# Products between the batches of the first group, and block turns on VectorE in a two-layer graph kernel

## The diff under test

The stage ahead of the batches is shortened to its first blocks, and the rest of it is done between the batches of the first group: blocks of 256 rows in place of 512, four buffers, and the transposed `x` packed by the host so that a block is one contiguous read. TensorE makes the products of block b + 1 ahead of batch b and the means of block b + 3 between the high and low parts of batch b; VectorE does the halves in place of GpSimd. The loads of `x` for the first two groups are issued at the end of the first group in place of its start.

In layer two the sums are no longer copied by ScalarE and turned by TensorE. VectorE multiplies them by a row of inverse degrees (now stored and loaded back beside the norms), turns them in 32 by 32 blocks back into PSUM, and adds the residual, at batches 4, 7 and 10 of the next group. This leaves the blocks themselves in another order, so the residual is read from DRAM in runs of 32 elements by four transfers, and the result is written as it lies, 4 KB for a partition; the host puts it in order.

```diff
...
+    out_v = out.rearrange("(g p t) d -> g p (t d)", p=P, t=TILES)
+    x1_blocks = x1_dram.rearrange("(g c r) (f b i) -> g b r f c i", c=GW // SQ, r=SQ, b=P // SQ, i=SQ)
...
+        binary = h[:].rearrange("p t d -> p (t d)").bitcast(BF16).rearrange("p (s k e) -> p s k e", s=XTS, k=KD)
+        scaled = h[:].rearrange("p t d -> p (t d)").rearrange("p (f e) -> p f e", f=KD)
+        drow = hlo[:].bitcast(F32).rearrange("p t d -> p (t d)")[:, 0:GW]
+        halves = hlo[:].bitcast(F32).rearrange("p t d -> p (t d)").rearrange("p (s e) -> p s e", s=XTS)
+        xt_buf = xg[:].rearrange("p q t d -> p (q t d)").rearrange("p (s k e) -> p s k e", s=XTS, k=KD)
...
+        def mean_bank(c):
+            return ps[:, 6 + c % 2, 0:CH]
+
+        def xw_bank(c):
+            return ps[:, 4 + c % 2, :]
...
+            def load_xt(c):
+                sp.dma_start(xt_buf[:, c % XTS, :, :], x_t[bass.ds(c * P, P), :].rearrange("p (k e) -> p k e", k=KD)
+                             ).then_inc(xt_in[c % XTS], 16)
...
+            load_xt(0)
+            load_adj(0, 0)
+            load_xt(1)
+            load_xt(2)
+            load_adj(0, 1)
+            load_xt(3)
+            load_adj(0, 2)
+            for c in range(XTS, NB):
+                sp.wait_ge(binary_ready, c - XTS + 1)
+                load_xt(c)
+                if c > SLOTS:
+                    slot_free1(c - 1 - SLOTS)
+                load_adj(0, c - 1)
+
+            for k in range(NB - 1, K1):
                 slot_free1(k - SLOTS)
                 load_adj(k // NB, k % NB)
...
+            def store_xw(c):
                 act.wait_ge(xw_ready, c + 1)
...
+                nc.scalar.activation(xw[:, c * JB:(c + 1) * JB, 0:D],
+                                     xw_bank(c).rearrange("p (t d) -> p t d", d=D),
                                      ACT.Copy).then_inc(xw_stored, 1)
-                if c >= G - EARLY - 1 and c < G - 1:
-                    split_hi(0, c - G + EARLY + 1)
...
             def split1(g, b):
-                if g or b >= EARLY:
-                    split_hi(g, b)
+                split_hi(g, b)
+                if 0 < g * NB + b <= NB:
+                    store_xw(g * NB + b - 1)
...
+                    if g == 0 and b == NB - 1:
+                        act.wait_ge(binary_ready, NB)
                         load_x(0, 0)
                         load_x(1, 1)
...
             def load_x1(g, q):
-                act.dma_start(xg[:, q, :, :], x1_v[:, bass.ds(g * TILES, TILES), :]).then_inc(x1_in, 16)
-
-            act.wait_ge(binary_ready, G)
+                for k in range(P // SQ):
+                    act.dma_start(xg[k * SQ:(k + 1) * SQ, q, :, :].rearrange("p t d -> p (t d)")
+                                  .rearrange("p (f c i) -> p f c i", f=KD, i=SQ),
+                                  x1_blocks[g, k]).then_inc(x1_in, 16)
...
+                        if b == 25:
+                            act.wait_ge(hlo_stored, 16 * (G - 1))
+                            load_degrees(0)
                     else:
-                        if b == 3:
-                            evacuate(g - 1, 1 - q, first=second)
                         if b == 12:
                             act.wait_ge(acc_free, 2 + G + g)
-                            act.dma_start(out_v[:, bass.ds((g - 1) * TILES, TILES), :],
-                                          xg[:, 1 - q, :, :]).then_inc(out_stored, 16)
+                            act.dma_start(out_v[g - 1], xg[:, 1 - q, :, :].rearrange("p t d -> p (t d)")
+                                          ).then_inc(out_stored, 16)
+                            load_degrees(g)
                     if b == (26 if first else 13):
...
-            def make_binary(c, rounds, q):
-                dve.wait_ge(xt_in[q], 16 * rounds)
+            def add_halves(c):
+                dve.wait_ge(xt_in[c % XTS], 16 * (c // XTS + 1))
+                if c >= XTS:
+                    dve.wait_ge(mean_ready, c - XTS + 1)
+                nc.vector.tensor_tensor(halves[:, c % XTS, :], xt_buf[:, c % XTS, 0, :], xt_buf[:, c % XTS, 1, :],
+                                        ALU.add).then_inc(halves_added, 1)
+
+            def make_binary(c):
                 dve.wait_ge(mean_ready, c + 1)
-                if c >= 2:
-                    dve.wait_ge(xw_ready, c - 1)
-                nc.vector.tensor_tensor(binary[:, q % 2, :, :],
-                                        xt_buf[q].rearrange("p (k e) -> p k e", k=KD),
-                                        mean_bank(q % 2)[:, None, :].broadcast_to([P, KD, GW]),
+                if c >= XTS:
+                    dve.wait_ge(xw_ready, c - XTS + 1)
+                nc.vector.tensor_tensor(binary[:, c % XTS, :, :], xt_buf[:, c % XTS, :, :],
+                                        mean_bank(c)[:, None, :].broadcast_to([P, KD, CH]),
                                         ALU.is_gt).then_inc(binary_ready, 1)
...
+            add_halves(0)
+            add_halves(1)
+            make_binary(0)
+            add_halves(2)
+            make_binary(1)
...
                     split1(g, b)
+                    if g == 0 and 0 < b < NB - 2:
+                        add_halves(b + 2)
+                    if g == 0 and 0 < b < NB - 1:
+                        make_binary(b + 1)
...
+            def scale_sums(g, q, f0=0, f1=KD):
+                nc.vector.tensor_tensor(scaled[:, f0:f1, :], acc2_banks(q)[:, f0:f1, :],
+                                        drow[:, None, :].broadcast_to([P, f1 - f0, GW]), ALU.mult
+                                        ).then_inc(scaled_ready, 1)
+
+            def turn_blocks(q, f0=0, f1=KD):
+                nc.vector.transpose(acc2_banks(q)[:, f0:f1, :], scaled[:, f0:f1, :]).then_inc(turned_back, 1)
+
+            def add_rest(q, f0=0, f1=KD):
+                rest = xg[:, q, :, :].rearrange("p t d -> p (t d)").rearrange("p (f e) -> p f e", f=KD)[:, f0:f1, :]
+                nc.vector.tensor_tensor(rest, acc2_banks(q)[:, f0:f1, :], rest, ALU.add).then_inc(acc_free, 1)
+
...
+                    elif b == 4:
+                        dve.wait_ge(parts_free, PARTS + K1 + g * NB)
+                        dve.wait_ge(drow_in, 16 * g)
+                        if g > 1:
+                            dve.wait_ge(turned_back, g - 1)
+                        scale_sums(g - 1, 1 - q)
                     elif b == 7:
-                        finish2(g - 1, 1 - q)
+                        dve.wait_ge(scaled_ready, g)
+                        turn_blocks(1 - q)
+                    elif b == 10:
+                        dve.wait_ge(turned_back, g)
+                        dve.wait_ge(x1_in, 16 * (P // SQ) * g)
+                        add_rest(1 - q)
...
+            means(0)
+            means(1)
...
+            products(0)
+            means(2)
             pe.wait_ge(consts, 5)
 
             def batch1(g, b, q):
                 k = g * NB + b
-                if k == NB - 2:
-                    pe.wait_ge(xw_stored, G)
+                if k < NB - 1:
+                    products(k + 1)
+                if k < NB:
+                    pe.wait_ge(xw_stored, k + 1)
                 pe.wait_ge(hi_ready, k + 1)
...
+                if k < NB - 3:
+                    means(k + 3)
                 pe.wait_ge(lo_ready, k + 1)
...
-            def turn_back(g, q):
-                pe.wait_ge(turned_in, g + 1)
-                for t in range(TILES):
-                    for f in range(KD):
-                        ins = nc.tensor.transpose(acc2(q, t)[:, f * P:(f + 1) * P],
-                                                  turned[:, f, t * P:(t + 1) * P], eye[:])
-                ins.then_inc(turned_back, 1)
...
-                    if not first and b == 3:
-                        turn_back(g - 1, 1 - q)
...
+    blocks = run_bass_kernel_spmd(nc, [arrays], core_ids=[0]).results[0]["out"]
+    return np.ascontiguousarray(
+        blocks.reshape(N // GW, P // SQ, SQ, x.shape[1] // P, GW // SQ, SQ).transpose(0, 4, 2, 3, 1, 5)).reshape(x.shape)
```

More of the change, by code:

```diff
@@ L37 @@
 XTS = 4
-EARLY = 4
+CH = JB * P
+SQ = 32
 LN_EPS = 1e-5
@@ L50, in two_layers @@
     LOADS = NB // SLOTS
-    assert D == 2 * P and G % XTS == 0 and NB == 32 and NB % SLOTS == 0 and TILES * D == BATCH
+    assert D == 2 * P and NB == 32 and NB % SLOTS == 0 and TILES * D == BATCH and XTS * KD * CH == 2 * TILES * D
     x1_dram = nc.dram_tensor("x1_scratch", [N, D], F32, kind="Internal").ap()
     hlo_dram = nc.dram_tensor("hlo_scratch", [N, D], F32, kind="Internal").ap()
-    norm_dram = nc.dram_tensor("norm_scratch", [1, N], F32, kind="Internal").ap()
+    norm_dram = nc.dram_tensor("norm_scratch", [1, 2 * N], F32, kind="Internal").ap()
     x_v = x.rearrange("(t p) d -> p t d", p=P)
@@ L84, in two_layers @@
         ncol = sb("norm_columns", [P, P])
-        nturn = sb("norm_turned", [TILES, P])
+        nturn = sb("rows_turned", [2 * TILES, P])
         ones = sb("ones", [P, 2], BF16)
```

(140 more changed lines are left out.)

10 lines of the change are left out of this document (removed).

## What the kernel has to compute

```python
h = jnp.maximum(_layernorm(x, axis=-1), 0.0)
# layer one: ba = maximum(sign(h), 0), xw = ba @ sign(weight).T
x = x + relu(adj @ xw)
h = jnp.maximum(_layernorm(x, axis=-1), 0.0)
# layer two
mask = adj > 0
head = mask / maximum(sqrt(sum(mask * mask, axis=-1)), 1e-12)
inc = adj + head
x = x + (inc @ h) / sum(inc, axis=-1)
```

## Baseline

| quantity | value |
|---|---|
| median of three executions | 2454.0 us (2453.39 to 2455.0) |
| the profiled execution | 2453.39 us, span 2451.7 us |
| TensorE (PE) busy | 2428.0 us, 99% of the span |
| VectorE (DVE) busy | 2248.9 us, 92% |
| ScalarE (ACT) busy | 1501.8 us, 61% |
| GpSimd (POOL) busy | 1255.6 us, 51% |
| chain that ended last | PE 96%, ACT, DVE, DMA and issue 1% each |
| granted TensorE clock | 1.0 over the span |
| DMA | 601.66 MB, mean 245 GB/s |

### One profiled run, no edit

One profiled execution on the slowest core, in us unless ns is written; L12 is line 12 of the kernel. 1 busy time (PEld: TensorE's weight loads), 2 busy tenths in 40 slices (PEclk: granted clock), 3 DMA queues, 4 the chain that ended last, 5 costly groups with the idle time before them and its releaser, 6 DMA issues.

```text
span 2451.7 us, 40040 instructions
## 1 busy us (share of the span) xinstructions
PE 2428.0 (99%) x14704; PEld 2169.1 (88%) x14704; DVE 2248.9 (92%) x3648; ACT 1501.8 (61%) x1572; POOL 1255.6 (51%) x540
## 2 busy tenths in 40 slices
PE   7999999999999999999999999999999999999999
PEld 4999999999999999978888888888888888888887
DVE  5999999999999999999999999999999999999996
ACT  5899999999999999844334344334433434433443
POOL 3000000000000000089888898888888888888887
PEclk9999999999999999999999999999999999999999
DMA  7889888888988888987666666666666666656662
GB/s 265 297 294 301 300 300 300 298 300 298 300 299 300 297 299 298 328 295 231 203 202 212 196 214 208 197 218 204 210 206 202 212 196 210 211 197 218 199 206 94
DMA packets 204245, 601.66 MB, mean 245 GB/s; under 512 B 18384, under 2 KB 66832, under 8 KB 204048
## 3 DMA queue, kind: packets, MB, share of 16 engines
q1 hardware_dynamic: 152080, 545.59, 67.1%
q10 hardware_dynamic: 51968, 53.52, 6.7%
HBM read 574.36 MB, written 24.67 MB: 244 GB/s over the span
## 4 chain that ended last, share of the span: by engine, by line
PE 96%; ACT 1%; DVE 1%; DMA 1%; issue 1%; POOL 0%; ACTq 0%; DVEq 0%; SPq 0%; POOLq 0%
PE ps L832 38%; PE ps L778 19%; PE ps L784 19%; PE ps L838 19%; ACT hi_ring L300 1%; PE ps L873 1%; DMA x_group<-x_t 0%; PE ps L738 0%; ACT inc_ring L305 0%; DMA inc_ring<-x_t 0%; PE ps L746 0%; DVE h_group L493 0%; POOL h_lo L283 0%; DVE ps L660 0%; DVE inc_ring L666 0%
## 5 line engine op out<-in xcount | busy, mean ns | idle before, releaser
L289 POOL TENSOR_TENSOR lo_ring<-inc_ring,hi_ring 128x1024 fp32r<-128x1024 f32 x512 | 1233.6, 2411 | 1162.5 <-ACT hi_ring L421 1156.6
L421 ACT ACTIVATE hi_ring<-inc_ring 128x1024 fp32r<-128x1024 f32 x512 | 543.6, 1062 | 838.3 <-PE ps L838 640.3
L832 PE MATMUL ps<-hi_ring,h_high 128*128 128x512 f32 x2044 | 796.8, 390 | 2.1 <-ACT hi_ring L421 2.1
L832 PE MATMUL ps<-hi_ring,xw_and_ones 128*128 128x512 f32 x2044 | 795.4, 389 | 0.0
L666 DVE TENSOR_TENSOR inc_ring<-adj_ring,ps 128x512 f32<-128x512 f32 x1024 | 658.2, 685 | 83.0 <-POOL lo_ring L289 81.2
L501 DVE TENSOR_TENSOR lo_ring<-adj_ring,hi_ring 128x1024 fp32r<-128x1024 f32 x512 | 626.2, 1226 | 55.4 <-ACT hi_ring L300 53.8
L660 DVE SCALAR_TENSOR_TENSOR ps<-adj_ring,ps 128x512 f32<-128x512 f32 x1024 | 659.5, 690 | 0.4 <-DVE ps L559 0.2
L300 ACT ACTIVATE hi_ring<-adj_ring 128x1024 fp32r<-128x1024 f32 x512 | 537.4, 1053 | 69.0 <-PE ps L784 60.9
L778 PE MATMUL ps<-xw_and_ones,hi_ring 128*128 128x258 f32 x4096 | 577.3, 283 | 0.0
L784 PE MATMUL ps<-xw_and_ones,lo_ring 128*128 128x258 f32 x4096 | 573.0, 282 | 0.0
L838 PE MATMUL ps<-lo_ring,h_high 128*128 128x512 f32 x2044 | 547.0, 389 | 0.7 <-POOL lo_ring L289 0.6
(11 more groups left out here) (81 smaller groups left out, 329.2 us busy)
## 6 DMA issues: line engine op xcount, KB each, us to landing
adj_ring<-adj_packed SPq DMA_DIRECT2D x1024, 512.0 KB, 4.4
x_group<-x ACTq DMA_DIRECT2D x16, 512.0 KB, 8.7
x_scratch<-x_group ACTq DMA_DIRECT2D x16, 512.0 KB, 6.6
x_group<-x_scratch ACTq DMA_DIRECT2D x16, 512.0 KB, 5.1
hlo_scratch<-h_lo ACTq DMA_DIRECT2D x15, 512.0 KB, 4.8
out<-x_group ACTq DMA_DIRECT2D x15, 512.0 KB, 5.4
xw_and_ones<-hlo_scratch ACTq DMA_DIRECT2D x7, 1024.0 KB, 10.0
inc_ring<-x_t SPq DMA_DIRECT2D x8, 512.0 KB, 5.2
```

The costliest lines, as they stand in the source:

```text
L289: nc.gpsimd.tensor_tensor(lo[:, s, :], inc[:, s % INCS, :], hi[:, s, :].bitcast(F32), ALU.subtract).then_inc(lo_ready, 1)
L421: nc.scalar.activation(hi[:, b % PARTS, :], inc[:, b % INCS, :], ACT.Copy).then_inc(hi_ready, 1)
L832: mm(acc2_t(q, f), part[:, JB * b + j, at:at + P], hi[:, b % PARTS, j * GW:(j + 1) * GW], start=b == 0 and j == 0 and part is hhi, stop=Fa ...
```

## Measured

Faster: a run takes 0.76% less time than it did.

The changed kernel takes 2434.77 us (median of four, 2434.59 to 2436.13) against 2453.69 us for the kernel before (median of four as well): a ratio of 0.9924, 95% interval 0.9912 to 0.9937, so about 19 us less. Measured a second time beside other kernels it took 2434.52 us (ratio 0.9920, 0.9904 to 0.9937). The profiled execution took 2436.13 us, span 2434.4 us, 17.3 us less than the span before.

The account below looks back on a forecast made before the run. TensorE was taken to bound both layers. Start -6, layer two -13.4, end -1, and +1 for the residual's short runs with later loads of x gave -19.4 us, so 2434.5 us, range 2427 to 2444.

Parts of the forecast that it names:

- TensorE's transposes, 13.4 us: Layer two: eight transposes leave TensorE in each group, 0.89 us a group; 15 groups give 13.4 us.
- VectorE can take the turning over: Layer two: VectorE gets about 3.9 us for three passes where it had 1.9 us; rings four deep should absorb them.
- The start, 6 us: Start and first group of layer one: products and means packed between batches gain 6 us, between 0 and 9.
- the packed work: First group of layer one: products and means packed between batches estimated at 30 us of TensorE.
- the allowance for late transposed blocks: First group of layer one: waits for the transposed blocks may add time; the gain was put at 6 us.
- The residual's short runs, 1 us: Layer two's residual loads: short runs make eight times the packets; with later loads of x, 1 us off the gain.
- The end, 1 us: End of the kernel: the sums need no copy by ScalarE and no turn by TensorE, 1 us less.
- The rival named: First group 3.5 us a batch (+20 us), adjacency held up 1 us at each group's end: 2470 us; slower 0.07.

## Review

### Why the prediction was right, and where three of its terms were not

The forecast was 2434.5 us and the measured time 2434.8 us, 18.9 us less than before. Direction and main terms were right; that the sum came within 0.3 us is luck: it set the gain at the start 5.4 us too low and the price of the residual's short runs 6.8 us too low, and counted 1 us at the end that was not there. So the terms are judged one by one. The main cause of the gain is that work went off or into the gaps of TensorE, which bounds both layers: 13.7 us by the transposes that it no longer makes in layer two, and 11.4 us by making the products between batches; 7.8 us were lost again at the turn between the layers, where ScalarE issued the residual's load in short runs.

*TensorE's transposes, 13.4 us.* The forecast took the eight transposes that leave TensorE at 0.89 us a group, 15 times. Right in mechanism and size. The distance from group to group fell from 87.93 us to 87.04 us, exactly 32 batches of 2.72 us, and layer two from its first matmul to the last of the same line from 1404.8 to 1391.1 us. With only eight transposes a group put back on TensorE, their results unused, the kernel took 2448.3 us, 13.6 us more. That ScalarE no longer copies the sums, and that the finish of a group no longer waits for TensorE, is worth nothing visible in these times.

*VectorE can take the turning over.* The forecast gave it about 3.9 us a group for three passes and expected the rings of four buffers to absorb them. Right. The passes measured 1.22, 1.25 and 1.22 us, 3.7 us a group. In all of layer two after its first matmul TensorE waited 0.3 us for the high and low parts. The slack became small, though: ScalarE's splits of layer two waited 543 us for VectorE's `inc` and 294 us for TensorE, where before it was 198 and 640 us. The Trainium skill's page "VectorE: DVE Perf Modes" (The three transpose paths) says that VectorE turns only separate 32 by 32 blocks; this kernel's use agrees (its result is ordered in such blocks), and it pays for it with the short runs of the residual, see below.

*The start, 6 us.* Right in mechanism, too small in size. The forecast set 30 us of products and means and 10 us ahead of the first batch against a first batch at 48.6 us, which leaves 8.6 us, and then took off more for late transposed blocks. Measured: the first batch at 10.8 us in place of 49.3, and the stretch from there to the first edge counts 92.3 us in place of 65.2, so the packed work cost 27.1 us. That is 49.3 - 10.8 - 27.1 = 11.4 us. The mis-sized terms are the packed work, 3 us too high, and the allowance for late transposed blocks, about 2.6 us for something that did not happen: all 6.1 us that TensorE waited for VectorE's halves lay ahead of the first batch. With the products made ahead of the batches and all else kept, the kernel took 2452.5 us, 17.8 us more: its first batch began at 55.2 us, so the work that cost 27.1 us between the batches took 44.4 us of waits and work ahead of them. The interleaving made the gain; smaller blocks without it cost 7.7 us at the start against the kernel before, some of it by a granted clock of 0.74 from 40 to 60 us.

*The residual's short runs, 1 us.* Wrong in place and size; this is the step of the forecast whose mechanism failed. It looked for the price in the DMA traffic and in the adjacency held up at each group's end. The traffic did no harm: the share of the DMA engines that ScalarE's queue took rose only from 6.7% to 8.5%, and no wait of TensorE on the adjacency shows. The price was in the issuing. Runs of 32 elements make 1024 pieces of a 128 KB transfer, and at the crowded turn between the layers ScalarE's queue needed 11.96 us for four such issues, where one issue had taken 0.40 us. The copy of the norms stood behind them: ScalarE computed nothing for 9.94 us before it; VectorE's first pass and the first split (ScalarE's high part of a batch) came late with it, and TensorE waited 9.5 us where it had waited about 2. With the residual read in runs of 1 KB, by four transfers at the same places (which leaves it in another order than the sums), the kernel took 2428.8 us; with the short runs kept but the first two loads moved to quiet places, 2428.5 us beside 2434.5 us. Both take 6.0 us off. Moving only the first load, to batch 24 of layer two's first group, gained 2.5 us: the four issues took 6.82 us there and the one behind them 4.50 us, more than the splits' lead over TensorE. In each of the 15 later groups the four issues took 3.5 to 5.5 us as well and TensorE did not wait: as these runs read, the price is what the issue takes beyond the splits' lead.

*The end, 1 us.* The forecast expected the end to be 1 us shorter without ScalarE's copy and TensorE's turn. Not there: from the last matmul of layer two's main line to the end the spans take 9.7 and 9.8 us. VectorE's three passes over the last half run one behind the other, 0.68 + 0.73 + 0.69 us, and they began 0.9 us after the last matmul, behind the passes over the first half.

In sum -11.4 - 0.1 + 7.8 - 13.7 + 0.1 = -17.3 us in the two profiled executions; the medians lie 18.9 us apart, mostly because the changed kernel's profiled execution was 1.4 us slower than its median (a second profile of it had a wait of 8.2 us at the turn in place of 9.5). The rival named, late transposed blocks in the first group at 3.5 us a batch and the adjacency held up at each group's end, did not come: a batch took 2.77 us, and the groups of layer two lie exactly 32 batches apart. What stays open is how the 11.96 us of issue divide between the pieces of the transfer and the other loads under way: with 1024 pieces each, four issues took 3.87 and 5.13 us at quiet places, and with 128 pieces each 2.35 us at the crowded one. Nor do the runs show which load crowds the place: during the issue of 7.03 us the DMA engines were full (share 1.07, against 0.82 at the quiet place), but SyncE's issues took 0.33 us each then as at other times.

### What to carry to other kernels

Here ScalarE both computes and issues transfers, and its compute stood behind the issue. Before a layout change that cuts a transfer into short runs, look at what stands behind the issue on that engine and how much lead it has, most of all where other loads are crowded. Work that a bound engine waits through in a stage of its own can go between batches in which it never waits: here it cost 27.1 us there and 44.4 us in a stage of its own. When a forecast comes out right, still compare stage by stage, since here 5 us too little gain at one place hid 7 us too little cost at another.

### What the runs showed of the hardware

- The time of one issue from ScalarE's queue was not a constant: 0.40 us for 512 KB in runs of 1 KB, a median of 0.69 us for 128 KB in runs of 128 B, and up to 7.03 us for one at the crowded turn. The Trainium skill's page "DMA: Bandwidth & Descriptors" (Issuing engines are not separate DMA queues) calls the sequencer's time to initiate a transfer usually small beside the transfer itself. The medians agree, 0.69 us to issue against 6.1 us from issue to landing; at the crowded turn they do not, where one issue took 7.03 us and its transfer landed 11.4 us after the issue.

```profile
L384 ACTq DMA_DIRECT2D x_group<-x_scratch x64: 564/692/7026, 1016.6 to 2334.9; - x64
```

- VectorE turned 128 x 1024 float32 from SBUF into PSUM in 1.25 us, hardly more than the 1.22 us of an elementwise pass over as many elements.
- After the 9.5 us wait TensorE's granted clock was at its lower level (0.50 of full speed, 1.2 GHz of 2.4) for the first matmuls of layer two, from 1033.5 to 1036.2 us, and 1.00 from 1037 us on; the row below is the mean of both. These matmuls followed each other by 0.43 us in place of 0.23. The length of the wait before did not decide it alone: after 1.8 us of waiting the kernel with long runs fell to 0.50 too, about 1 us into layer two, while the kernel before and the one with the first loads at quiet places, after waits of the same length, stayed at 1.00. No time lost by the low clock shows: layer two took 1391.1 us in the changed kernel, with long runs and with the first loads at quiet places. At 1.00 the last of these waited 0.9 us more in its first batches for the high and low parts (2.1 + 0.6 us in all, 1.8 of them at the turn), where the changed kernel waited 0.3.

```profile
1033.50:1040.00 6.50, 6.50 (x23) 5.30 (x24) 6.23 (x11) 1.81 (x2) 4.71 (x2) 0.77 0.45 154
```
